# A mixture-of-experts layer with a dense FFN: W2 split by columns, the first two chunks interleaved, x turned by DMA

**Trace summary.** The page is one execution under the profiler, slowest core; times in us unless marked ns, Lnnn a source line. Parts: engine busy times, 40 slices in busy tenths (PEclk is TensorE's granted clock), DMA queues, the critical chain, the costliest instruction groups (busy, mean ns, idle before and its releaser), DMA issues.

```text
span 1830.4 us, 27926 instructions; the slowest of 8 cores (1809.0 to 1830.4 us)
## 1 busy us (share of the span) xinstructions
PE 1750.0 (96%) x10210; PEld 976.2 (53%) x10210; DVE 568.3 (31%) x1203; ACT 728.2 (40%) x1311; POOL 439.3 (24%) x446
## 2 busy tenths in 40 slices
PE   4989999999999999999999599999999999999996
PEld 2434444444444444444444366666666666666663
DVE  2245433233332332433211032233322332323332
ACT  2311312313214123132140266666566665666652
POOL 3001200201102002011021124433344325343321
PEclk9999999999999999999999899999999999999998
DMA  9995455656466556555547746678788689997874
GB/s 186 193 177 127 93 95 121 112 122 132 56 144 103 118 108 102 121 124 69 135 51 215 226 101 124 141 176 198 137 190 206 127 150 217 200 212 140 225 137 58
DMA packets 154854, 259.44 MB, mean 142 GB/s; under 512 B 96176, under 2 KB 96560, under 8 KB 152784
## 3 DMA queue, kind: packets, MB, share of 16 engines
q0 software_dynamic: 57424, 178.23, 51.6%
q1 hardware_dynamic: 96720, 78.40, 16.5%
q10 hardware_dynamic: 576, 1.02, 0.2%
HBM read 418.47 MB, written 102.24 MB: 284 GB/s over the span
## 4 chain that ended last, share of the span: by engine, by line
PE 90%; DMA 4%; SPq 2%; DVE 1%; another core or an unknown queue 1%; issue 1%; ACT 0%; POOL 0%; POOLq 0%; DVEq 0%; ACTq 0%
PE ps L344 23%; PE ps L435 21%; PE ps L350 21%; PE ps L452 21%; PE ps L267 3%; SPq L1007 2%; DMA big<-fW 2%; DMA yb<-x 2%; PE ps L311 1%; DMA y<-yb 1%; PE ps L278 0%; DMA y<-big,reps 0%; PE ps L288 0%; POOL big L1140 0%
## 5 line engine op out<-in xcount | busy, mean ns | idle before, releaser
L344 PE MATMUL ps<-big 128*128 128x512 bf16 x2048 | 452.0, 381 | 9.3 <-DMA big<-fW 7.6
L350 PE MATMUL ps<-big 128*128 128x512 bf16 x2048 | 447.9, 379 | 6.8 <-DMA big<-fW 3.8
L435 PE MATMUL ps<-big 128*128 128x256 bf16 x3552 | 398.3, 274 | 19.2 <-DVE yb L647 15.6
L452 PE MATMUL ps<-big 128*128 128x512 bf16 x1776 | 389.2, 379 | 0.0
L435 PEld LDWEIGHTS ps<-big 128*128 128x128 bf16 x3552 | 349.6, 98 | 69.6 <-issue 19.7
L554 ACT ACTIVATE big<-ps,bb,big 128x256 bf16<-128x256 f32 x576 | 280.5, 580 | 179.8 <-PE ps L435 161.4
L350 PEld LDWEIGHTS ps<-big 128*128 128x128 bf16 x2048 | 199.1, 98 | 245.5 <-issue 8.7
L344 PEld LDWEIGHTS ps<-big 128*128 128x128 bf16 x2048 | 198.8, 98 | 245.7 <-issue 15.5
L534 ACT ACTIVATE big<-ps,csts 128x512 bf16<-128x512 f32 x256 | 176.3, 689 | 372.8 <-PE ps L344 372.8
L452 PEld LDWEIGHTS ps<-big 128*128 128x128 bf16 x1776 | 173.8, 98 | 201.9
L835 DVE SCALAR_TENSOR_TENSOR big<-ps,reps,big 128x512 f32<-128x512 f32 x148 | 111.1, 751 | 490.4 <-PE ps L452 490.4
(11 more groups left out here) (116 smaller groups left out, 555.5 us busy)
## 6 DMA issues: line engine op xcount, KB each, us to landing
ws<-eW POOLq DMA_DIRECT2D x96, 384.0 KB
yb<-x SPq DMA_DIRECT2D x34, 512.0 KB, 10.9
y<-yb SPq DMA_DIRECT2D x32, 512.0 KB, 4.6
xin<-x SPq DMA_DIRECT2D x30, 512.0 KB, 8.6
big<-fW POOLq DMA_DIRECT2D x14, 1024.0 KB, 71.0
xs<-xn SPq DMA_DIRECT2D x14, 256.0 KB, 7.4
xs<-hgG SPq DMA_DIRECT2D x14, 256.0 KB, 9.1
big<-fW POOLq DMA_DIRECT2D x4, 512.0 KB, 43.5
```

The lines of the kernel that those rows point to most:

```text
L344: mm = t.matmul(UPB[n % 3][:, :], big[:, O_W1 + f * 1024 + k * 128:O_W1 + f * 1024 + (k + 1) * 128], big[:, xo + k * 512:xo + (k + 1) * 51 ...
L350: return t.matmul(dn_bank(hn)[:, :], big[:, O_H + f * 512 + i * 128:O_H + f * 512 + (i + 1) * 128], big[:, O_W2 + f * 1024 + h * 512:O_W2 ...
L435: mm = t.matmul(EB[q][:, j * 256:(j + 1) * 256], big[:, w + f * 1024 + k * 128:w + f * 1024 + (k + 1) * 128], big[:, x0 + k * 256:x0 + (k ...
L452: mm = t.matmul(ED[h][:, :], big[:, h0 + f * 256 + i * 128:h0 + f * 256 + (i + 1) * 128], big[:, w + f * 1024 + h * 512:w + f * 1024 + (h ...
```

**Old kernel.**

| | before |
|---|---|
| median of 3 runs | 1850.24 us (1837.69 to 2006.76) |
| the profiled execution | 1831.96 us, span 1830.4 us |
| granted TensorE clock, mean of a core | 0.987 to 0.993 |
| PE busy | 1750.0 us (96%) |
| ACT, DVE, POOL busy | 728.2, 568.3, 439.3 us |
| queue of software-issued DMA / queue of SyncE and ScalarE | 51.6% / 16.5% of 16 engines' span |
| chain that ended last | PE 90%, DMA 4%, SyncE's queue 2% |

**Task.**

```python
xn  = layernorm(x)                        # x: 8 x 4096 tokens, 1024 wide, fp32
# router: 2 of 6 experts for each token
h   = gelu(layernorm(xn @ r1_w + r1_b) * ln_g + ln_b)          # 1024 -> 512
p   = softmax((h @ r2_w + r2_b) / temp + route_bias)           # 512 -> 6, top 2 kept
# experts: 1024 -> 1536 -> 1024; gelu for even ones, silu for odd ones
moe = sum over the two picks of p_e * (act(xn @ W1[e] + b1[e]) @ W2[e] + b2[e])
# dense FFN: 1024 -> 4096 -> 1024
ffn = relu(xn @ fW1 + fb1) @ fW2 + fb2
y   = x + moe + ffn
```

**Modification.**

- W1 and W2 are laid out in DRAM with one row for each partition. W2 is kept as a left and a right half of the output columns, each half loaded in five pieces, left first.
- The first chunk's down work does the left half for four tiles of tokens at once, then the right half; the second chunk's up tiles are interleaved with it from the ninth step on (`LAG = 8`), and take its hidden tile's place as it is used.
- x tiles 4 to 7 are loaded when most of W1 has landed, turned in the first chunk's down work, and copied out by ScalarE. Tiles 8 to 31 are turned by a DMA of SyncE's queue.
- The first chunk's residuals are loaded and stored in halves of the columns. The last two residuals (30, 31) go to `xin`, and all four of the last chunk are loaded before the DMA turns of the expert blocks.
- Expert weight casts: 11 pieces in the second chunk, 15 in each of chunks 2 to 6, 10 in the last one (before: 15 in each of chunks 1 to 6, 6 in the last one). The replicated rows and the fp32 identity are loaded later.

```diff
-W2G = [(0, 2), (2, 2), (4, 4), (8, 4), (12, 4), (16, 4), (20, 4), (24, 4), (28, 4)]
+W2G = [(0, 4), (4, 4), (8, 8), (16, 8), (24, 8)]
+LAG = 8
...
             def table():
                 t.wait_ge(d_tg, 16)
+                t.wait_ge(d_rp, 32)
...
             def turn_x(g):
                 t.wait_ge(v_xn, g + 1)
-                if g == 4:
-                    t.wait_ge(a_pe, 4)
-                if g >= 8:
-                    t.wait_ge(v_y, 8 * (g // 4 - 2) + 5 + g % 4)
+                if g in (4, 5):
+                    t.wait_ge(a_h, NF)
+                elif g in (6, 7):
+                    t.wait_ge(a_pe, g - 1)
...
-            def down_first():
+            def down_first_left():
+                t.wait_ge(a_h, NF)
+                for f in range(NF):
+                    for gi, (f0, _) in enumerate(W2G):
+                        if f0 == f:
+                            t.wait_ge(d_w2[0][gi], 16)
+                    if f == 17:
+                        turn_x(4)
+                        turn_x(5)
+                    for i in range(4):
+                        mm = down_mm(i, i, 0, f)
+                        if f == NF - 1:
+                            mm.then_inc(s_dn, 1)
+
+            def down_first_right_up():
+                turn_x(6)
+                turn_x(7)
                 router_h(0, 0)
                 router_h(0, 1)
-                for f in range(NF):
-                    if f == 3:
+                for n in range(NF + LAG):
+                    if n == 3:
                         router_h(0, 2)
                         router_h(0, 3)
-                    if f == 11:
-                        turn_hg(0)
-                    if f == 14:
+                    if n == 12:
+                        turn_hg(0, 0)
+                    if n == 13:
+                        turn_hg(0, 1)
+                    if n == 15:
                         logits(0)
-                    if f == 19:
+                    if n == 21:
                         ranks(0)
+                    if n in (24, 25, 26, 27):
+                        router_h(1, n - 24)
+                    if n == 34:
+                        turn_hg(1, 0)
+                    if n == 35:
+                        turn_hg(1, 1)
+                    if n == 37:
+                        logits(1)
+                    if n < NF:
+                        for gi, (f0, _) in enumerate(W2G):
+                            if f0 == n:
+                                t.wait_ge(d_w2[1][gi], 16)
+                        for i in range(4):
+                            if n == 0:
+                                t.wait_ge(v_y, i + 1)
+                            mm = down_mm(4 + i, i, 1, n)
+                            if n == NF - 1:
                                 mm.then_inc(s_dn, 1)
+                    if n >= LAG:
+                        if n == LAG:
+                            t.wait_ge(a_pe, 8)
+                            t.wait_ge(v_he, 4)
+                        up_tile(1, n - LAG)
...
             def down(c):
                 r = c + 1
                 for j in range(8):
+                    elif c == 1:
+                        if j == 1:
+                            ranks(1)
+                        if j in (2, 4):
+                            router_h(r, j - 2)
+                            router_h(r, j - 1)
+                        if j == 7:
+                            turn_hg(r, 0)
+                            turn_hg(r, 1)
...
             def store_xn(g):
                 sp.wait_ge(v_xn, g + 1)
+                if g >= 8:
+                    i = g % 4
+                    o = xt0(g // 4)
+                    if i == 0:
+                        sp.wait_ge(s_lg, g // 4)
+                        sp.wait_ge(s_up, NF * (g // 4 - 1))
+                    dst = big[:, o:o + 4096].rearrange("p (k s) -> p k s", k=KD)[:, :, i * 128:(i + 1) * 128]
+                    sp.dma_start_transpose(dst, xn_tile(g)).then_inc(d_xt[i % 2], 16)
                 sp.dma_start(xs[g * 128:(g + 1) * 128, :], xn_tile(g)).then_inc(d_xs[g % 2], 16)
 
             def load_res(g):
-                if g >= 2:
-                    sp.wait_ge(d_y[g % 2], 16 * (g // 2))
+                if g >= 30:
+                    sp.wait_ge(v_fi, 2)
+                    sp.dma_start(ybv(g), x_rows(g)).then_inc(d_rl[g % 2], 16)
+                    return
...
-            sp.wait_ge(s_up, 6)
+            sp.wait_ge(d_w1[6], 16)
             load_x(4)
             load_x(5)
...
                 if r < NCH:
                     store_xn(4 * r + 2)
                     store_xn(4 * r + 3)
+                else:
+                    load_res(4 * c + 2)
+                    load_res(4 * c + 3)
                 store_y(4 * c)
-                load_res(4 * c + 2)
+                if r < NCH:
+                    load_res(4 * c + 2)
...
                     turn_xg(0)
                     turn_xg(1)
                 store_y(4 * c + 1)
-                load_res(4 * c + 3)
+                if r < NCH:
+                    load_res(4 * c + 3)
...
             for gi, (f0, n) in enumerate(W1G):
                 if gi == 1:
                     g.wait_ge(d_x0[3], 16)
-                g.dma_start(big[:, O_W1 + f0 * 1024:O_W1 + (f0 + n) * 1024].rearrange("p (f s) -> p f s", f=n),
-                            dF1[f0:f0 + n, :, :].rearrange("f p s -> p f s")).then_inc(d_w1[gi], 16)
+                g.dma_start(big[:, O_W1 + f0 * 1024:O_W1 + (f0 + n) * 1024],
+                            dF1[:, f0 * 1024:(f0 + n) * 1024]).then_inc(d_w1[gi], 16)
+            for h in range(2):
+                for gi, (f0, n) in enumerate(W2G):
+                    o = h * 16384 + f0 * 512
+                    g.dma_start(big[:, O_W2 + o:O_W2 + o + n * 512], dF2[:, o:o + n * 512]).then_inc(d_w2[h][gi], 16)
+                    if h == 0 and gi == 3:
...
+            for k in range(4):
+                g.wait_ge(s_up, NF + 17 + 4 * k)
+                cast_piece(k)
+            for k in range(7):
+                g.wait_ge(s_dn, 9 + k)
+                cast_piece(4 + k)
+                if k == 2:
+                    scatter_slots(1)
+            for c in range(2, NCH - 1):
+                n = 11 + 15 * (c - 2)
...
+            for k in range(10):
+                if k == 5:
+                    scatter_slots(NCH - 1)
+                g.wait_ge(s_up, NF * (NCH - 1) + 2 + 2 * k)
+                cast_piece(86 + k)
             g.wait_ge(v_fi, 1)
             g.wait_ge(d_tb[0], 512)
             g.wait_ge(d_tb[1], 512)
```

More of the change, by code:

```diff
@@ L177, in build @@
         d_w1 = [sem(f"ffn_w1_loaded{i}") for i in range(len(W1G))]
-        d_w2 = [sem(f"ffn_w2_loaded{i}") for i in range(len(W2G))]
+        d_w2 = [[sem(f"ffn_w2_{h}_loaded{i}") for i in range(len(W2G))] for h in ("left", "right")]
+        d_r0 = [sem(f"residual_first{i}_loaded") for i in range(4)]
+        d_y0 = [sem(f"y_first{i}_stored") for i in range(4)]
         d_r = sem("router_weights_loaded")
@@ L261, in router_h @@
                         t.wait_ge(a_ht, 2 * r)
-                if i >= 2:
+                if i >= 2 and r != 1:
                     t.wait_ge(v_he, 4 * r + i - 1)
@@ L313, in turn_x, with up_tile @@
                 mm.then_inc(s_px, 1)
+            def up_tile(c, f):
+                xo = xt0(c)
+                n = NF * c + f
+                if n >= 3:
+                    t.wait_ge(a_h, n - 2)
+                for k in range(KD):
+                    mm = t.matmul(UPB[n % 3][:, :],
+                                  big[:, O_W1 + f * 1024 + k * 128:O_W1 + f * 1024 + (k + 1) * 128],
+                                  big[:, xo + k * 512:xo + (k + 1) * 512], start=(k == 0), stop=(k == KD - 1))
+                mm.then_inc(s_up, 1)
@@ L317, in up @@
                 for f in range(NF):
[L318 to L341, removed]
-                        ranks(c)
[L343 to L346, removed]
@@ L354, in down_first @@
-            def down_first():
+                                big[:, o:o + 512], start=(f == 0), stop=(f == NF - 1))
+            def down_first_left():
+                t.wait_ge(a_h, NF)
+                for f in range(NF):
+                    for gi, (f0, _) in enumerate(W2G):
+                        if f0 == f:
+                            t.wait_ge(d_w2[0][gi], 16)
[6 more added lines that the diff above has]
+                            mm.then_inc(s_dn, 1)
@@ L459, in pe @@
                 turn_x(i)
-            up(0)
-            down_first()
-            for c in range(1, NCH):
+            up_first()
+            down_first_left()
+            down_first_right_up()
+            down(1)
+            for c in range(2, NCH):
                 up(c)
@@ L559, in act @@
             a.dma_start(idB[:, :], dIdB[:, :]).then_inc(d_id, 16)
-            for dst, src in ((cst, dCst), (idF, dIdF), (rep, dRep)):
-                a.dma_start(dst[:, :], src[:, :]).then_inc(d_c, 16)
-            for g in range(4):
```

(123 more changed lines are left out.)

298 lines of the change are left out of this document (161 added, 137 removed).

**Outcome.** New time over old: 1.0182, so slower.

| | before | after |
|---|---|---|
| median of the runs | 1858.26 us (6 runs) | 1938.13 us (1882.41 to 2180.85, 6 runs) |
| ratio of after to before | | 1.0182, interval 1.0099 to 1.0265 |
| measured again, with other runs on another chip | 1840.93 us (20 runs) | 1861.40 us (4 runs), ratio 1.0126, interval 1.0014 to 1.0238 |
| the profiled execution | 1831.96 us, span 1830.4 us | 1882.41 us, span 1880.9 us |
| PE busy | 1750.0 us | 1761.1 us |

On a chip with all eight cores at work some executions fall into a slower state of a die's clock; the ratios and all that follows leave these out. The change made the kernel slower, by 1.3 to 1.8%.

A forecast was written before the change was run, and what follows sets the result against it. TensorE, busy 96% of the span, was taken to bound the kernel. Gains of 10.8 (turns), 4 (start) and 6.6 us (switch to experts) made 21 us off about 1843 us: 1822 us, range 1803 to 1848.

The forecast's parts named there:

- The term: Last chunk: ten casts instead of six delay the table's gather, so TensorE stalls 6 to 12 us for the table.
- The switch to the experts: Last chunk into experts: the 15.6 us wait for the last residual goes, a 6 to 12 us table stall comes; net 6.6 us.
- The start: Up to the third chunk: up tiles end 7 us earlier, W2 and router waits take some; 4 us net.
- The turns: x tiles 8 to 31, turned by DMA, spare TensorE 0.45 us each, 10.8 us in all.
- The strongest way to the other side: DMA turns slow casts, table 25 us late, chunk 2's router waits 22 us: 1860 us; over 2% slower: 0.06.

**Why the prediction was wrong.**

It forecast 1822 us, 21 us less than before, in a range of 1803 to 1848 us. The kernel took 1882 us in its fastest run and was 1.8% slower than before; four later runs on another chip took 1845 to 1869 us, 1.3% slower. Its three gains (fewer turns, an earlier start, an earlier residual) were taken in full, the last at the size that it had on the slowest core, while each new wait was taken too small or not seen. As the mean of the eight cores of the profiled executions the time did not fall by 21 us, it rose by 23.

**The main cause: ten casts in front of the table.** In the last chunk GpSimd issues ten casts of expert weights where it issued six, and only then gathers the table that TensorE needs. The gather went out 65 to 74 us into the chunk in place of 41 to 46, TensorE waited 4.7 to 14.9 us, and the chunk took 126.0 us on average where it took 112.2: 13.8 us lost, on all eight cores (9 at least). With the casts given back to the early chunks the wait vanished, the chunk took 112.0 us again on cores without a halt of ScalarE, and the typical core fell from 1834 to 1838 us to 1817 us, below the 1821 of the kernel before on the same chip (two runs); with the slot scatters moved as well it was 1811.5 us in five runs, where the change as it is took 1833.8 on that chip. The prediction saw this wait and forecast 6 to 12 us of stall; 10.1 us came on average. It missed what stands behind a stall: TensorE's granted clock was 0.59 over the 20 us around a wait of 14.4 us, and the first matmuls after it started 427 ns apart before the pace came back to 216, which added 1.2 to 3.0 us. Halts of ScalarE, told below, lengthened the chunk further on two cores. The term was 9 us and should have been 14.

**The switch to the experts.** The step said that the 15.6 us wait for the last residual goes. It did. But the 15.6 us came from the slowest core; the others had 0 to 13 us of it, 7.4 us on average over all eight, so the expert stage got shorter by 7.1 us on average. Net of the table, the switch was to give 6.6 us and cost 6.7. With the ten casts alone put into the kernel before, the typical core lost 9 us and the time rose by 0.3%, which its interval does not tell from nothing: the last chunk got 10.5 us longer, but the late table gave the residual time to land, and the expert stage got 6.5 us shorter. A change that removes one of two overlapping waits earns little until the other is gone as well.

**The start.** The step counted 4 us of gain, and the mean of the cores lost 8.9 (3 to 9 us, as executions differ). Its first half was right: the up tiles ended 11 us earlier on the slowest core (80 us against 91) and 8 us on average, where 7 was forecast. All of it was given back 30 us later, where on that core TensorE waited 9.1 us for the last piece of W2's left half and 6.4 us for residual halves that took 43 us to land behind the weights, and ran at a mean granted clock of 0.83 between 110 and 145 us. The DMA engines were busy all through the first 145 us in both kernels (0.94 to 1.08 of their time); the new order of loads moved the waits and did not take them away. The router of the third chunk then waited 2 to 13 us for tiles that were loaded and turned late, as forecast, but had been priced into the 4 us far too low. With these tiles turned by TensorE in place of the DMA the third chunk started only 2.5 us earlier on six cores, so most of the cost is not the DMA's turn; that it is the tiles' late arrival is argued and not tested.

**The turns.** 0.45 us a tile was right: chunks 3 to 6 take 118.8 us on cores without halts of ScalarE, 1.8 less than the 120.5 before, about 7 us together. The chunk ahead of them lost this and more (122.8 us at best, 128.2 on average), since the second router's selection now comes 3.4 us late there, and since further stalls of TensorE for ScalarE fall into it. On two cores these are a new cost of the turns by DMA, which the prediction put at nothing: the issue of one turn held SyncE's queue for 9.4 us, a residual's load came late behind it, VectorE and then ScalarE waited, and TensorE stood for 7.7 and 5.2 us. With the turns back on TensorE no core of one execution had it, but neither had two executions with the turns by DMA, so this is read from the trace and not settled by an experiment.

**What the prediction did not have at all.** On some cores ScalarE stands idle for 2 to 10 us, once 14, while GpSimd issues its eight indirect scatters and just after, and if a halt is longer than the 3.5 us that three PSUM banks cover, TensorE stalls in front of an up tile. On the slowest core this stood for 26.7 us of waits in the FFN part and for chunks of 123 to 132 us. With the scatters moved into the down work no core showed such a stall in those chunks. It is no product of the change: the kernel before has it, up to 5.5 us on two cores, and with ten casts up to 10 us on one. It accounts for part of the 26 to 47 us by which the slowest core stood above the typical one, where 18 was usual: in the profiled execution that core's chunks 2 to 6 took 37 us longer than those of a core without halts, and its expert blocks 25 to 29 us longer, where TensorE waited 19.5 us for VectorE and its signals came late as well. Whether the change makes the halts longer, or its runs only drew more of them, seven runs don't decide. The trace shows what ScalarE waits for: in the halt of 9.1 us the matmuls that finish its three tiles ended at 592.97 to 596.42 us, and their updates of its semaphore are recorded at 601.03 to 601.23 us, where 0.02 us after the matmul is the rule. With the scatters moved into the down work such late updates appeared there, up to 7.9 us late. Why TensorE's updates come late beside GpSimd's indirect DMAs, on some cores and not on others, stays open.

**The strongest way to the other side** that it named (table 25 us late because turns slow the casts, router waits 22 us) came out in part: both waits came, at 5 to 15 and 2 to 13 us, but the table was late because four more casts stood in front of it: with the turns back on TensorE its gather still went out 65 to 72 us into the chunk.

With both edits, the casts given back and the scatters moved, the changed kernel took 1811.5 us on its typical core, 5 us less than the kernel before on that chip, and 1826.7 us as mean of the slowest, 8 us less (ratio 0.9963, interval 0.9902 to 1.0024). What its gains are worth once the two costs are off is thus less than half of the 21 us forecast, and not resolved from nothing.

**What to carry to other kernels.**

Price a new stall at its length plus the slow-clock stretch behind it, and before counting a gap as gain, look at all cores and ask which other wait would fill its place. A chain of DMAs that each wait for the one before (here casts, 5 to 10 us each) works like one more serial engine: count how many stand in front of the first thing that TensorE needs. Where the DMA engines are busy all through the start, as here, moving a load moves the wait.

**What was not expected of the hardware.**

- ScalarE stood still for 2 to 10 us, once for 14.35 us, while GpSimd issued eight indirect scatters of 1.0 us each, on some cores of a run and not on others, though the tile it was to read was finished. TensorE's updates of its semaphore were recorded late, some 8 us after the matmul for the first of three tiles and all three within 0.2 us. With the scatters moved into the down work the stalls of TensorE went and the late updates moved along; with x turned without DMA they stayed.
- A single wait of 14.4 us left TensorE at the 1.2 GHz level until after it had resumed, so that 20 us of the last chunk passed at a mean granted clock of 0.59.
